# A graph layer on one core: edge weights by blocks, and KV folded into Wo

### Which function is being tuned?

```
xn = layernorm(x)
# graph attention, 8 heads of 64
el, er = logits of xn through W_src, W_dst          # [6250, 8] each
e      = leaky_relu(el[src] + er[dst], 0.2)         # [100000, 8]
a      = softmax of e over the edges of one dst
gnn    = segment_sum((xn @ W_val + b_val)[src] * a, dst)
# mixer, per head: positive random features
Q_phi, K_phi = phi(xn @ Wq), phi(xn @ Wk);  V = xn @ Wv
KV     = K_phi^T V
mix    = (Q_phi KV) / (Q_phi sum(K_phi)) @ Wo
x      = x + gnn + mix
x      = x + routed_ffn(layernorm(x))
```

### What was edited?

Logits are gathered in blocks of four columns of the layout (64 gathers), the last block first, each block with a count of its own; five blocks go before the write of `er_starts`, the rest after it. The targets on 128 partitions come from transposes of `negdst` instead of a broadcast of `dst` by DMA. As each block lands it is turned, added, and taken through the leaky ReLU and the backward maximum; the forward maximum, the correction at the chunk ends and the subtraction follow by blocks. The chunk ends are exchanged by one matmul with a 0/1 matrix. `scan_x` moves from the space of the value ring to `R1`, so the ring's first gathers do not wait for the weights. In the mixer's last pass KV is multiplied into Wo once, Q_phi is divided by its sum directly, and the buffers of a group are doubled.

```diff
+def block_tiles(k):
+    return NCH * (min(TB * k + TB, CT) - TB * k)
+def logits_by(k):
+    return sum(block_tiles(j) for j in range(k, NB, 2))
...
-        scan_e = R1[:, CL:2 * CL]
+        scan_x = R1[:, CL:2 * CL]
-        scan_x = R2[:, 8448:8448 + CL]
...
-            for c in range(NCH):
-                eng.dma_start(scan_m[H * c:H * c + H, :].bitcast(INT32), dst[c * CL:(c + 1) * CL].partition_broadcast(H)).then_inc(S["dst_loaded"], 16)
-            eng.wait_ge(S["ends_ready"], 1)
-            eng.dma_start(ends_tab, ends).then_inc(S["ends_written"], 16)
...
-            gather_logits(0, ERAT)
+            def gather_logits(k):
+                if k + 2 < NB:
+                    eng.wait_ge(logits_in[k % 2], 16 * logits_by(k + 2))
+                for g in range(TB * k, min(TB * k + TB, CT)):
+                    for c in range(NCH):
+                        t = c * CT + g
+                        eng.indirect_dma_start(out=ELP[:, g, c, :], out_offset=None, in_=el_tab[:, :],
+                                               in_offset=bass.IndirectOffsetOnAxis(ap=src_i[:, t:t + 1], axis=0)).then_inc(logits_in[k % 2], 16)
+            for k in range(NB - 1, NB - 1 - EARLY, -1):
+                gather_logits(k)
...
-            gather_logits(ERAT, ET)
+            for k in range(NB - 1 - EARLY, -1, -1):
+                gather_logits(k)
             eng.wait_ge(S["xm_ready"], 2 * G)
             eng.wait_ge(S["wo_psum"], 2 * G)
+            eng.wait_ge(S["er_t_copied"], NB)
...
             for u in range(ET // 2):
-                if u == 2:
-                    eng.wait_ge(S["weights_kept"], NB)
                 eng.wait_ge(S["tile_free"], 2 * u + 2)
                 gather_pair(u)
...
-            def attention(g):
-                pe.wait_ge(S["attn_ready"], g)
-                for c in range(C):
-                    mm(chunk(0, c, 0, GT), kvb[:, c, :], xnT_all[:, c, bass.ds(g * GT, GT)])
...
+            for c in range(C):
+                last = mm(ps[:, c, :], kvb[:, c, :], w_o[:, c, :])
+            last.then_inc(S["fold_psum"], 1)
...
+            for k in range(NB):
+                pe.wait_ge(S["targets_ready"], k + 1)
+                if k >= 2:
+                    pe.wait_ge(S["dst_t_copied"], k - 1)
+                turn_block(targets[k % 2], k, k % 2, k * TB)
+                if k >= 2:
+                    pe.wait_ge(S["er_t_copied"], k - 1)
+                turn_block(ert, k, 2 + k % 2)
...
+            for k in range(NB - 1, -1, -1):
+                if k < NB - 2:
+                    pe.wait_ge(S["el_added"], NB - 2 - k)
+                else:
+                    pe.wait_ge(S["dst_t_copied"], NB)
+                pe.wait_ge(logits_in[k % 2], 16 * logits_by(k))
+                turn_block(ELP, k, k % 2)
+            pe.wait_ge(S["er_t_copied"], NB)
+            pe.wait_ge(S["spread_ready"], 1)
+            mm(ps[:, 2, 0:4 * NCH], same[:, :], spread.rearrange("q k c -> q (k c)")).then_inc(S["cand_psum"], 1)
...
-                v.tensor_tensor(out=attnT.rearrange("p (b n) -> p b n", b=2), in0=two(0), in1=rq.rearrange("p (b n) -> p b n", b=2), op=ALU.mult)\
+                v.tensor_tensor(out=attnT[b], in0=xnT_all[:, :, bass.ds(g * GT, GT)], in1=rq.rearrange("p (k n) -> p k n", k=KC), op=ALU.mult)\
                     .then_inc(S["attn_ready"], 1)
...
-            st.done(v.tensor_tensor_scan(out=scan_m, data0=scan_p[:, 0:CL], data1=scan_x, initial=FAR, op0=ALU.add, op1=ALU.max))
-            st.done(v.tensor_tensor_scan(out=rev(scan_e), data0=rev(scan_p[:, 1:CL + 1]), data1=rev(scan_m), initial=FAR, op0=ALU.add, op1=ALU.max))
+            for i, k in enumerate(range(NB - 1, -1, -1)):
+                lo, hi = columns(k)
+                x_ = scan_x[:, lo:hi]
+                v.wait_ge(S["seg_t_psum"], 2 * NB + i + 1)
+                v.tensor_tensor(out=x_, in0=x_, in1=ps[:, k % 2, 0:hi - lo], op=ALU.add).then_inc(S["el_added"], 1)
+                v.wait_ge(S["el_added"], i + 1)
+                st.done(v.scalar_tensor_tensor(out=x_, in0=x_, scalar=0.2, in1=x_, op0=ALU.mult, op1=ALU.max))
+                st.done(v.tensor_tensor_scan(out=rev(scan_m[:, lo:hi]), data0=rev(scan_p[:, lo + 1:hi + 1]), data1=rev(x_),
+                                             initial=FAR if k == NB - 1 else scan_m[:, hi:hi + 1], op0=ALU.add, op1=ALU.max))
+                st.done(v.tensor_tensor_reduce(out=spare[:, 0:hi - lo], in0=scan_d[:, lo:hi], in1=x_, scale=1.0, scalar=3.0 * FAR,
+                                               op0=ALU.add, op1=ALU.max, accum_out=last_max[:, k:k + 1]))
...
             for k in range(NB):
-                lo_, hi_ = TB * k * P, min(TB * k * P + TB * P, CL)
-                v.tensor_tensor(out=scan_x[:, lo_:hi_], in0=scan_x[:, lo_:hi_], in1=scan_e[:, lo_:hi_], op=ALU.subtract)\
-                    .then_inc(S["shifted"], 1)
+                lo, hi = columns(k)
+                m_, x_ = scan_m[:, lo:hi], scan_x[:, lo:hi]
+                st.done(v.tensor_tensor_scan(out=m_, data0=scan_p[:, lo:hi], data1=m_, initial=cfl[:, 0:1] if k == 0 else scan_m[:, lo - 1:lo],
+                                             op0=ALU.add, op1=ALU.max))
+                st.done(v.scalar_tensor_tensor(out=m_, in0=scan_d[:, lo:hi], scalar=cfl[:, 1:2], in1=m_, op0=ALU.add, op1=ALU.max))
+                v.tensor_tensor(out=x_, in0=x_, in1=m_, op=ALU.subtract).then_inc(S["shifted"], 1)
```

More of the change, by code:

```diff
@@ L36 @@
 LOGLAG = 2
-ERAT = 300
+EARLY = 5
 XW = D + 2
@@ L230, in gps_layer @@
         vout = R2[0:P, 14592:15616].rearrange("p (j n) -> p j n", j=2)
[L232 to L240, removed]
+        xm = [wk(1024 * b, 1024).rearrange("p (j n) -> p j n", j=2) for b in range(2)]
+        rq = wk(2048, 1000)
+        attnT = [wk(3048 + 1000 * b, 1000).rearrange("p (k n) -> p k n", k=KC) for b in range(2)]
+        targets = [work[0:P, 5048 + 512 * b:5560 + 512 * b].rearrange("p (g c h) -> p g c h", c=NCH, h=H) for b in range(2)]
+        ends, chunk_of, spread = wk(3700, 4), wk(3704, NCH), wk(3720, 4 * NCH).rearrange("q (k c) -> q k c", k=NCH)
+        candv, cfl, last_max, spare = wk(3784, 2 * NCH), wk(3816, 2), wk(3820, NB), wk(5500, TB * P)
         onehot = [wk(2112 + 128 * s, P) for s in range(2)]
@@ L292, in gps_layer @@
         names = """elr_params omega_params xn_ready xnT_ready elr_ready idx_loaded val_params proj_params consts_ready
[L293 to L294 removed]
+            row_ready er_zeroed er_ready heads_in el_written pe_passed lt_psum lt_copied ln_var ln_std elr_psum v_psum vg_read lq_psum wo_loaded er_started ert_loaded xm_ready wo_psum
+            attn_ready sp_passed xm_back x1_ready x1_kept
             block_summed experts_loaded y_ready xs_normed xs_transposed
[L296 removed]
+            pool_step pool_passed tops_loaded node_ready tops_below tops_psum looked_up_a looked_up_b starts_moved chunk_er iota_ready
             weights_kept tile_free vals_ready slots_ready hots_ready hots_psum onehot_free acc_free welr_ready
[L298 to L299 removed]
+            xn_transposed fq_read kt_psum lq_read vg_psum v_copied fk_read fk_psum kt_copied qt_psum
+            phi_ready kv_added kv_psum qt_copied fq_psum kvb_ready phiq_ready qkv_psum el_added spread_ready cand_psum fold_psum fold_kept targets_ready seg_t_psum negdst_ready
             f_psum cmp_ready hi_psum weights_ready weights_psum hi_ready msg_ready onehot_ready xT6_ready
             gate_read gate_psum xn2_ready xn2_transposed col_ready col_psum cnt_ready cnt_psum pre_ready
[L302 removed]
+            pre_psum gA_ready gT_psum xsT_copied y_psum act_step var_ready std_ready kexp_done qexp_done dst_t_copied
             er_t_copied shifted dve_step dve_passed dve_misc""".split()
         S = {n: sem(n) for n in names}
+        logits_in = [sem(f"logits_in{q}") for q in range(2)]
         x_loaded = [sem(f"x_loaded{b}") for b in range(NXI)]
@@ L401, in _ @@
             eng.wait_ge(S["chunk_er"], 16)
-            eng.dma_start(er_starts[0:NCH, :], sm[0:NCH, 0, :]).then_inc(S["heads_written"], 16)
-            eng.wait_ge(S["heads_written"], 16)
+            eng.dma_start(er_starts[0:NCH, :], sm[0:NCH, 0, :]).then_inc(S["ert_loaded"], 16)
+            eng.wait_ge(S["ert_loaded"], 16)
             eng.dma_start(R2[0:P, 8448:8448 + ET * H], er_starts.rearrange("(p r) h -> p (r h)", p=P)).then_inc(S["ert_loaded"], 16)
[L405 to L411, removed]
@@ L413, in _, with pair_rows, load_x_again, store_xm @@
-            trips(eng, G, trip)
-            for j in range(2):
-                eng.wait_ge(xm_out[j], 16 * G)
+            def pair_rows(tab, g):
+                return by_tile(tab)[:, bass.ds(2 * g, 2), :]
+            def load_x_again(g, b, u):
+                if not isinstance(u, int) or u >= 1:
+                    eng.wait_ge(xm_out[b], 16 * u)
+                eng.dma_start(xm[b][0:P, :, :], pair_rows(x, g)).then_inc(xm_in[b], 16)
+            def store_xm(g, b):
+                eng.wait_ge(S["xm_ready"], 2 * g + 2)
```

(165 more changed lines are left out.)

27 lines of the change are left out of this document (3 added, 24 removed).

### Where does the old version spend its time?

The page is one execution under the profiler, slowest core; times in us unless marked ns, Lnnn a source line. Parts: engine busy times, 40 slices in busy tenths (PEclk is TensorE's granted clock), DMA queues, the critical chain, the costliest instruction groups (busy, mean ns, idle before and its releaser), DMA issues.

```text
span 3417.9 us, 46952 instructions
## 1 busy us (share of the span) xinstructions
PE 2742.1 (80%) x10591; PEld 1696.2 (50%) x10592; DVE 1549.3 (45%) x2425; ACT 991.3 (29%) x2549; POOL 2276.2 (67%) x1845
## 2 busy tenths in 40 slices
PE   4659999999999788831377778888999999943998
PEld 2346667676767544511233444454555555532543
DVE  5612222222222377726733444555555565656432
ACT  2312222222222100002144444454555555520111
POOL 7277777877777777760288888787777777700354
PEclk9879999999999999976699999898999999965999
DMA  5421111111111233351155566667677777740111
GB/s 151 134 69 33 27 36 27 30 27 36 27 30 27 62 90 89 89 77 17 48 160 158 160 161 171 175 173 177 174 182 182 184 189 183 184 136 0 36 48 41
DMA packets 285719, 342.03 MB, mean 100 GB/s; under 512 B 167601, under 2 KB 186776, under 8 KB 285416
## 3 DMA queue, kind: packets, MB, share of 16 engines
q0 software_dynamic: 218592, 223.91, 28.9%
q1 hardware_dynamic: 64515, 113.60, 11.1%
q10 hardware_dynamic: 2562, 3.97, 0.4%
HBM read 286.72 MB, written 55.05 MB: 100 GB/s over the span
## 4 chain that ended last, share of the span: by engine, by line
POOL 37%; PE 22%; issue 19%; DVE 10%; DMA 6%; DVEq 3%; ACTq 1%; ACT 1%; SPq 1%; POOLq 0%
POOL R L504 29%; PE ps L586 20%; POOL R L538 7%; DMA R<-val_tab,src_i 3%; POOL er_starts L516 2%; DVE R L1288 1%; DMA R<-el_tab,src_i 1%; DVEq L1291 1%; DVEq L1288 1%; DMA work<-in_x_dram 1%; PE ps L847 1%; DVE work L1379 1%; DVEq L1292 1%; DVE R L1324 1%; DVE R L1268 0%
## 5 line engine op out<-in xcount | busy, mean ns | idle before, releaser
L586 PE MATMUL ps<-R,work 125*125 (+3 forms) x5240 | 1795.2, 492 | 122.8 <-DVE R L1288 96.4
L586 PEld LDWEIGHTS ps<-R,work 125*125 125x125 f32 (+2 forms) x5240 | 878.2, 194 | 961.2 <-issue 954.2
L538 POOL DMA_INDIRECT R<-val_tab,src_i x800 | 1050.0, 1313 | 423.0 <-issue 192.9
L504 POOL DMA_INDIRECT R<-el_tab,src_i x800 | 981.4, 1227 | 362.1 <-issue 362.1
L1288 DVE TENSOR_TENSOR R<-R (+1 forms) x800 | 515.8, 689 | 577.7 <-POOLq L544 305.3
L988 ACT ACTIVATE work<-work 125x125 f32<-125x125 f32 x900 | 277.6, 308 | 555.9 <-PE ps L586 462.8
L586 PE MATMUL ps<-work,R 128*128 128x250 f32 x1600 | 359.5, 383 | 49.8 <-DVE work L1150 49.8
L985 ACT ACTIVATE work<-work,negdst 125x125 f32<-125x125 f32 x900 | 353.4, 393 | 112.1 <-issue 87.5
L586 PEld LDWEIGHTS ps<-work,R 128*128 128x128 f32 x1600 | 309.0, 194 | 87.1 <-issue 49.9
L586 PE MATMUL ps<-R 128*128 (+5 forms) x716 | 171.2, 390 | 70.6 <-DVE work L1202 39.5
L1160 DVE TENSOR_TENSOR R<-ps,R 125x512 f32<-125x512 f32 x50 | 34.6, 691 | 356.9 <-PE ps L586 356.9
(11 more groups left out here) (234 smaller groups left out, 2075.9 us busy)
## 6 DMA issues: line engine op xcount, KB each, us to landing
R<-el_tab,src_i POOLq DMA_INDIRECT x800
R<-val_tab,src_i POOLq DMA_INDIRECT x800
work<-in_x_dram SPq DMA_DIRECT2D x25, 500.0 KB
work<-R SPq DMA_DIRECT2D x25, 500.0 KB
val_tab<-R SPq DMA_DIRECT2D x50, 250.0 KB
work<-in_x_dram SPq DMA_DIRECT2D x50, 250.0 KB
xm_tab<-work SPq DMA_DIRECT2D x50, 250.0 KB
work<-xm_tab SPq DMA_DIRECT2D x50, 250.0 KB
```

What stands on the lines that cost most here:

```text
L504: eng.indirect_dma_start(out=ELP[:, t % CT, t // CT, :], out_offset=None, in_=el_tab[:, :], in_offset=bass.IndirectOffsetOnAxis(ap=src_i[: ...
L538: eng.indirect_dma_start(out=ring[:, (2 * u + s) % RING, :], out_offset=None, in_=val_tab[:, :], in_offset=bass.IndirectOffsetOnAxis(ap=sr ...
L586: return pe.matmul(o, l, r, start=start, stop=stop)
```

### How long did it take before?

| what | value |
|---|---|
| median of three runs | 3434.51 us |
| the profiled execution's own time; its span | 3419.7 us; 3417.9 us |
| busy: PE, DVE, ACT, POOL | 2742.1, 1549.3, 991.3, 2276.2 us |
| starts of the reciprocal in the mixer's last pass | 1442.82, 1454.70, 1466.58 us |
| last addition of that pass ends | 1489.4 us |
| last weights copied (`EW`) | 1679.23 + 0.69 us |
| 1490 to 1559 us: PE busy, DMA share, granted clock | 0.00 us, 0.59, 0.50 |
| 1559 to 1690 us: PE, DVE, ACT, POOL busy | 29.41, 106.19, 27.94, 2.44 us |
| 2790 to 2990 us: PE, POOL busy | 189.74, 156.66 us of 200 |

### What was predicted before the run?

The prediction took the wait chain through GpSimd's last logit gather and the serial work behind it as the bound. Products 112 us earlier plus 10 us from value gathers made 122 us: 3312 us, between 3285 and 3348.

### Did it help?

Faster: a run takes 3.3% less time than it did.

The changed kernel takes 3318.19 us (median of four runs, 3301.4 to 3321.86) against 3429.52 us for the kernel before beside it; the ratio is 0.9668, 95% interval 0.9632 to 0.9704, so 111 us less. The profiled execution took 3321.86 us, with a span of 3320.1 us.

What follows compares the result with a forecast made beforehand.

Steps and rivals of the forecast that it cites:

- the logits' landing bounds the kernel there: Before the products: waits run through GpSimd's last logit gather, then about 130 us of one chain; mixer's last pass off it.
- the broadcast delays the logits: Last logit gathers: copying dst loads the DMA engines; without it logits land at 1530 us, not 1559.
- the pass would end near 1445 us: Mixer's last pass: VectorE needs about 9.5 us per group instead of 11.9, so it ends near 1445 us.
- The fold: Mixer's last pass: multiplying KV into Wo once costs some 7 us.
- The pitch: Mixer's last pass: time per group falls from 11.9 us to about 9.5 us, VectorE's work.
- a logit block: VectorE's work on logits: twelve blocks at about 3 us each, done near 1527 us, and one behind the landing.
- a block of the last stage: After the landing: thirteen blocks of scan, maximum and subtraction at 2.4 us each, 31 us.
- targets, starts and their scan: VectorE after the mixer's last pass: about 45 us, the scan 13.2 us of it.
- the last weights: End of the chain before the products: ready at 1571 us against 1680, with products about 112 us earlier.
- the work by blocks fits beside the gathers: Between mixer's last pass and products: most of the 130 us becomes work done while gathers still run.
- the ring: Value gathers: sixteen tiles wait instead of four; twelve at 1.65 us are 20 us of GpSimd's time, 10 counted.
- gathering by blocks: Slower case, chance 0.03: over 0.17 us more per each of 800 logit gathers; at 0.2 us, 3470 us.

### Why was the prediction right?

The forecast was 3312 us, 122 us less; measured were 3318 us, 111 us less. The main cause of the gain: the chain that ends in the first product of the message phase no longer waits for the last logits. Before the change it began when they landed, at 1559.1 us, and took 129.5 us; now it begins when the mixer's last pass ends, at 1462.9 us, and takes 125.5 us, of which VectorE is busy for 118.2 us. That these are the two starts was shown from both sides: with the old pass put back into the changed kernel the pass ended 24.0 us later and the first product came 24.2 us later, and with the broadcast of dst taken out of the kernel before, the logits landed 29.8 us and the product came 27.6 us earlier, with 25.6 us less in the whole.

The first product came 100.2 us earlier. Of these, 26.4 us are the earlier end of the pass, and 73.8 us are that the product follows this end by 125.5 us and no longer by 199.3. Without its broadcast the kernel before needed 175.0 us for that stretch, 24.3 us less, and the changed kernel with its blocks held until all logits had landed 146.9 us, so the overlap of blocks and gathers is worth 21.4 us. The remaining 28.1 us lie between those two kernels, which differ in the trip of the chunk ends through DRAM, in the passes over 6250 columns, and in targets and starts that are done ahead of the landing; these were not tried one by one.

Point by point:

- That the logits' landing bounds the kernel there, and the mixer's pass is off the chain: right for the kernel before. With the new pass alone that kernel took 3438.5 us, 11 us more and not less, since the broadcast then met gathers that GpSimd had still to issue and held them up for 33.3 us.
- That the broadcast delays the logits, and they would land at 1530 us without it: right. Without it the lag from issue to landing was 2.6 us instead of 37.3, and the landing 1529.3 us in the kernel before.
- That the pass would end near 1445 us, at 9.5 us per group: mis-sized. The step held VectorE's work for its bound (and 24 pitches shorter by 2.4 us, with 7 us for the fold, give 1438 us and not 1445). The fold was sized well, 8.0 us by the start of the first division. The pitch was not: measured were 10.75 us per group and an end at 1462.9 us, because each group moves a load and a store of 500 KB, the stores follow one another at about 10.3 us each, and each waits behind a load that waits for the store before. Issuing the stores from another queue left the pitch at 10.60 us, so the order on the queue is not the cause; the transfers' own pace fits both, and a third buffer was not tried. Between 1210 and 1440 us the profile shows a DMA share of 0.35 at 96 GB/s, so it isn't that all engines are full. On the engines used, the Trainium skill, "DMA: Bandwidth & Descriptors", section "Why a DMA increments its semaphore by 16 and not by 1", says that a transfer issued so gets the largest number up to 16 that divides its outermost sizes; for 125 rows that is 5 of 16, a share of 0.31 by estimate. The trace is compatible with that: from 1230 to 1330 us the queue of these loads and stores had a share of 0.26, and GpSimd's gathers one of 0.09. No run here shows single engines.
- That a logit block takes 3 us and a block of the last stage 2.4 us: too low. They took 3.44 and 2.66 us, as a pass over 500 columns takes 0.68 us where the passes over 6250 columns, 6.67 us, come to 0.53 us for as many. The twelve blocks before the last thus took 39.9 us instead of 36, but targets, starts and their scan took 40.8 us instead of 45, which made that good. VectorE began the last logit block at 1543.65 us and not near 1527, then, because the pass had ended 18 us late; the last gather had been issued at 1527.8 us.
- That the last weights would be copied at 1571 us instead of 1680, and products start 112 us earlier: they were copied at 1586.7 us, and the product came 100.2 us earlier. The 1680 us were misread: the fourth of thirteen copies ends there, the last at 1687.0 us. Nor do 1571 and 1680 us differ by 112 us but by 109; read rightly the same working gives 116 us, and the chain came 16 us short of that.
- That the work by blocks fits beside the gathers: right, and worth 21.3 us at the first product; with the blocks held until all logits had landed the kernel took 3340.9 us, 23 us more by the medians.
- That the ring, filled early, gives 10 of its 20 us: not shown. With its wait put back the kernel took 3321.6 us, a ratio to the kernel before of 0.9703 (0.9682 to 0.9725) against 0.9668 (0.9632 to 0.9704), intervals that overlap. In the profiled executions the message phase and all behind it took 1729.3 us before the change and 1731.7 us after it.
- That gathering by blocks could cost over 0.17 us per gather and turn the gain (by its own sum 122 us over 800 gathers, 0.15 us, would have done): it did not. The 800 logit gathers took 1007.2 us of GpSimd and 341.6 us of idle time against 981.4 and 362.1 us, 0.01 us more for each.

So the mechanism was right and one term on the chain, the pass, was 18 us off. That the sum came within 11 us in 122 is partly luck: the pass, put 18 us too early, made the forecast gain larger, and the weights of the kernel before, read 7 us too early, made it smaller. And of the 111 us by the medians only 97.8 us show in the two profiled executions, all of them ahead of the first product.

### What carries over to other kernels?

Before the pieces of a serial stretch are shortened, look for the event that starts it: here the stretch stayed some 125 us long and still started 96 us earlier, once it no longer had to wait for the last gather. Running the blocks beside the gathers was worth 21 us of the 100, no more than the earlier end of the pass before them (26 us) or the missing bulk transfer (24 us in the kernel before). A part off the critical path can be worth 24 us behind another change and cost 11 us alone, so the parts of such a change are to be timed together. A bulk transfer started in the shadow of small gathers is not free: it is paid at the last gather's landing, or in the engine that issues them, here with 30 to 35 us either way.

### What did the runs show of the hardware that was not expected?

- Passes of VectorE held GpSimd's indirect DMAs. A logit gather that normally takes 1.21 us took 16.12 us, from 1484.13 to 1500.25 us, beside VectorE's scan (13.18 us from 1483.28 us) and the scalar pass behind it (3.42 us, to 1499.91 us); the next took 4.19 us beside a pass of 3.48 us. In the kernel before without its broadcast, a comparison of two inputs (6.67 us) made one of 6.52 us. In each case the gather ended within 1.1 us behind the pass. So a long pass of the engine that waits for gathers can delay the gathers themselves, here by some 18 us, by estimate from the two. The Trainium skill, "SBUF — State Buffer", section "SBUF: two separate sides", tells of a port pair shared by VectorE and GpSimd that one of them holds for a whole instruction, and warns of passes in a two-port mode; of passes with two SBUF inputs it says that they contend only with a GpSimd instruction that reads SBUF. The trace agrees, if the gather's read of its indices counts as such; no run here shows the lock itself.
- A broadcast of 3.2 MB (128 partitions x 25,000 bytes) from one queue, at a DMA share of 0.61 and 62 GB/s, delayed gathers of 32-byte rows from 2.6 to 37.3 us, and kept GpSimd from issuing any for 33.3 us when it started 30 us earlier: one of the pauses that GpSimd makes after every 39 of these gathers, 2.3 to 6.0 us long until then, fell under it. What GpSimd waits for in these pauses, and what in the queues delays the gathers, was not tried.
